# A graph attention layer: features as the stationary operand, exponentials streamed for four tiles, leaky relu as a sum and one exponential

## The diff under test

The features, with a column of ones beside them, become the stationary operand (128x65), and the transposed exponentials of four row tiles are streamed past it, 512 columns at a time. The result comes out transposed (65x512), its last row holds the row sums; it is copied to SBUF, turned back by four transposes and divided. The leaky relu is written as 0.2 s + 0.8 max(s, 0): ScalarE computes the second part with one Relu, GpSimd adds it, and one exponential in place follows. The tile buffer holds eight tiles where it held four, masks run five tiles ahead where they ran three, and a batch is prepared two ahead instead of one, with its input copied by DMA and not by GpSimd. The copies of the transposed input move from ScalarE to VectorE.

```diff
-    AHEAD = 3
+    AHEAD = 5
+    SLOPE = 0.2
+    R = D + 1
...
+        Hb = [m.sb(f"Hb{q}", [P, NT, R]) for q in range(2)]
+        Z = m.sb("Z2", [P, NT, N])
+        up = m.sb("up2", [P, 2, N])
+        mx = m.sb("mx2", [P, NT])
...
+        ET = [m.sb(f"ET{h}", [P, NT, HALF]) for h in range(2)]
+        OT = m.sb("OT2", [R, HALF])
...
-        psO = m.ps("psO", [P, NT, D])
+        psA = m.ps("psO", [R, HALF])
         psV = m.ps("psV", [P, HALF])
+        psN = psV[:, 0:4 * R].rearrange("p (t r) -> p t r", r=R)
...
-            with eng.Fori(0, B // 2 - 1) as i:
+            with eng.Fori(0, B // 2 - 2) as i:
                 unit(2 * i + 1, 1)
                 unit(2 * i + 2, 0)
-            unit(B - 1, 1, last=True)
+            unit(B - 3, 1)
+            unit(B - 2, 0, ending=True)
+            unit(B - 1, 1, ending=True, last=True)
+
...
+            @block.sync
+            def _(sp):
+                def stage(b, q):
+                    sp.dma_start(Xb[q][:, :, :], X[:, :, bass.ds(b, 1), :].squeeze(2)).then_inc(staged[q], 16)
+
+                def unit(b, q, first=False, ending=False, last=False):
+                    if not ending:
+                        sp.wait_ge(S["t_ps"], 2 * b + 2)
+                        apart(sp, c)
+                        stage(b + 2, q)
+
+                stage(0, 0)
+                stage(1, 1)
+                phases(sp, unit)
             @block.gpsimd
             def _(pool):
-                def stage(b, q):
-                    pool.tensor_copy(Xb[q][:, :, :], X[:, :, b, :]).then_inc(S["staged"], 1)
+                def join(b, q, t):
+                    g = NT * b + t
+                    pool.wait_ge(S["relu"], g + 1)
+                    pool.tensor_tensor(out=Z[:, t, :], in0=Z[:, t, :], in1=up[:, t % 2, :], op=ALU.add)\
+                        .then_inc(S["joined"], 1)
...
             @block.tensor
             def _(pe):
...
+                def transpose(b, t, first=False):
                     g = NT * b + t
...
+                    pe.wait_ge(S["exps"], g + 1)
+                    for k in range(2):
+                        if not (first and t == 0):
+                            pe.wait_ge(S[f"ev{k}"], g)
+                        for j in range(4):
+                            end = pe.transpose(psE[k][:, cols(j)], Z[:, t, cols(4 * k + j)], ident[:, :])
+                        end.then_inc(S["transposed"], 1)
+
+                def attend(b, q, half, quarter, early=False):
+
+                    if quarter == 0:
+                        if half:
+                            for k in range(2):
+                                pe.wait_ge(S[f"ev{k}"], NT * (b + 1))
+                        else:
+                            for k in range(2):
+                                pe.wait_ge(S[f"ev{k}"], NT * b + 4)
+                        if not early:
+                            pe.wait_ge(S["ot"], 2 * b + half)
+                    for j in (2 * quarter, 2 * quarter + 1):
+                        last = pe.matmul(psA[:, :], Hb[q][:, j, :], ET[half][:, j, :], start=(j == 0), stop=(j == NT - 1))
+                    if quarter == 3:
+                        last.then_inc(S["o_ps"], 1)
+
+                def turn(i):
+                    pe.wait_ge(S["ot"], i + 1)
+                    for t in range(4):
+                        last = pe.transpose(psN[:, t, :], OT[:, cols(t)], ident[0:R, 0:R])
+                    last.then_inc(S["on_ps"], 1)
+
+                def unit(b, q, first=False, ending=False, last=False):
+                    for t in range(NT):
+                        transpose(b, t, first)
+                        if t >= 4:
+                            attend(b, q, 0, t - 4, first)
+                        elif not first:
+                            attend(b - 1, 1 - q, 1, t)
                         if t == 0 and not first:
...
+                            pe.wait_ge(S["o1"], 2 * b - 2)
+                            turn(2 * b - 2)
+                        if not ending:
+                            if t == 1:
+                                if not first:
+                                    pe.wait_ge(S["o1"], 2 * b - 1)
+                                else:
+                                    pe.wait_ge(S["v"], 1)
+                                prepare_x(b + 2, q, 0)
+                            if t == 2:
+                                prepare_x(b + 2, q, 1)
                             if t == 3:
...
+                                pe.wait_ge(S["masked"], NT * (b + 1))
+                                prepare_e(b + 2, q)
+                        if t == 5 and not last:
+                            if not ending:
+                                pe.wait_ge(S["e1"], b + 3)
+                            else:
+                                pe.wait_ge(S["o1"], 2 * b - 1)
+                            prepare_v(b + 1, 1 - q)
+                        if t == 6 and not first:
+                            if not last:
+                                pe.wait_ge(S["v"], b + 2)
+                            else:
+                                pe.wait_ge(S["o1"], 2 * b - 1)
+                            turn(2 * b - 1)
+
+                prepare_x(0, 0, 0)
+                prepare_x(0, 0, 1)
+                prepare_e(0, 0)
+                pe.wait_ge(S["e1"], 1)
+                prepare_x(1, 1, 0)
+                prepare_x(1, 1, 1)
+                prepare_e(1, 1)
+                pe.wait_ge(S["e1"], 2)
                 prepare_v(0, 0)
-                prepare_e(0, 0, True)
                 phases(pe, unit)
-                attend(B - 1, 1, NT - 1)
+                for t in range(4):
+                    attend(B - 1, 1, 1, t)
+                pe.wait_ge(S["o1"], 2 * B - 2)
+                turn(2 * B - 2)
+                pe.wait_ge(S["o1"], 2 * B - 1)
+                turn(2 * B - 1)
             @block.scalar
             def _(act):
...
-                def exps(b, q, t, early=False):
+                def rise(b, q, t, early=False):
+
                     g = NT * b + t
-                    r = t % 4
-                    act.wait_ge(S["bias"], g + 1)
+                    act.wait_ge(S["masked"], g + 1)
                     if not early:
                         act.wait_ge(S["joined"], g - 1)
...
+                    act.activation(up[:, t % 2, :], Z[:, t, :], ACT.Relu, bias=e1[q][:, t:t + 1],
+                                   scale=(1.0 - SLOPE) / SLOPE).then_inc(S["relu"], 1)
+
+                def exps(b, q, t):
+                    act.wait_ge(S["bias"], 2 * b + t // 4 + 1)
+                    act.wait_ge(S["joined"], NT * b + t + 1)
+                    act.activation(Z[:, t, :], Z[:, t, :], ACT.Exp, bias=nb[:, t:t + 1]).then_inc(S["exps"], 1)
...
+                def evict(b, t, early=False):
+                    g, half = NT * b + t, t // 4
+                    act.wait_ge(S["transposed"], 2 * g + 1)
+                    if t % 4 == 0 and not early:
+                        act.wait_ge(S["o_ps"], 2 * b + half - 1)
+                    act.activation(ET[half][:, 0:4, cols(t % 4)], psE[0][:, :].rearrange("p (j n) -> p j n", n=P), ACT.Copy)\
+                        .then_inc(S["ev0"], 1)
+
+                def unit(b, q, first=False, ending=False, last=False):
+                    for t in range(NT):
+                        rising, tile = later(b, q, t, 3, last), later(b, q, t, 1, last)
+                        if tile:
+                            exps(*tile)
+                        if rising:
+                            rise(*rising)
+                        evict(b, t, first)
+                        if t == 5 and not last:
+                            copy_v(b + 1, 1 - q, first)
+                        if t == 7 and not first:
                             exp_o(b - 1)
...
+                act.wait_ge(S["ones"], 2)
+                copy_v(0, 0, True)
+                for t in range(2):
+                    rise(0, 0, t, early=True)
+                rise(0, 0, 2)
+                exps(0, 0, 0)
...
             @block.vector
             def _(dve):
+                def copy_t(b, q, half):
+                    dve.wait_ge(S["t_ps"], 2 * b + half + 1)
+                    dve.tensor_copy(Tb[q][:, cols(half, HALF)], psV[0:D, :]).then_inc(S["t"], 1)
+
+                def copy_o(i, early=False):
+                    dve.wait_ge(S["o_ps"], i + 1)
+                    if not early:
+                        dve.wait_ge(S["on_ps"], i)
+                    dve.tensor_copy(OT[:, :], psA[:, :]).then_inc(S["ot"], 1)
+
...
+                def mask(b, q, t, early=False):
...
+                    dve.tensor_tensor_reduce(out=Z[:, t, :], in0=psS[q][:, :],
+                                             in1=neg[:, t, :], scale=SLOPE, scalar=LOWEST, op0=ALU.add, op1=ALU.max,
+                                             accum_out=mx[:, t:t + 1]).then_inc(S["masked"], 1)
+
+                def bias(b, q, half, early=False):
+
```

(114 more changed lines are left out.)

145 lines of the change are left out of this document (16 added, 129 removed).

## What the kernel has to compute

```python
def _L3_gnn_ref(h, adj, W, a):
    Wh = jnp.einsum('bnf,of->bno', h, W)
    e1 = Wh @ a[:F_OUT]
    e2 = Wh @ a[F_OUT:]
    e = jax.nn.leaky_relu(e1[:, :, None] + e2[:, None, :], negative_slope=0.2)
    att = jnp.where(adj[None, :, :] > 0, e, NEG)
    att = jax.nn.softmax(att, axis=-1)
    h_prime = jnp.einsum('bij,bjo->bio', att, Wh)
    return jax.nn.elu(h_prime)
...
x = _layernorm(x + _L3_gnn_ref(x, adj, L3_gnn_W, L3_gnn_a), axis=-1)
```

## The kernel as it stood

| what | value |
|---|---|
| time, median of 3 runs (lowest to highest) | 3682.37 us (3678.33 to 3684.62) |
| profiled execution, its span | 3679.44 us, 3677.6 us |
| last layer: first mask starts, last division by the row sums starts | 3356.2 us, 3650.0 us |
| the first of the eight divisions starts | 3403.5 us |
| in 3400 to 3440 us: busy TensorE, VectorE, ScalarE | 36.88, 34.70, 26.55 us of 40 |
| one masked tile on VectorE, one exponential on ScalarE | 1219 ns, 1148 ns |
| one copy out of PSUM, VectorE and ScalarE | 687 ns, 578 ns |

### One profiled run, no edit

One profiled execution on the slowest core, in us unless ns is written; L12 is line 12 of the kernel. 1 busy time (PEld: TensorE's weight loads), 2 busy tenths in 40 slices (PEclk: granted clock), 3 DMA queues, 4 the chain that ended last, 5 costly groups with the idle time before them and its releaser, 6 DMA issues. The chain is left out here.

```text
span 3677.6 us, 57084 instructions
## 1 busy us (share of the span) xinstructions
PE 3058.5 (83%) x14520; PEld 1582.7 (43%) x14520; DVE 2678.1 (73%) x4518; ACT 2419.6 (66%) x2987; POOL 1833.8 (50%) x982
## 2 busy tenths in 40 slices
PE   8886999999984888888888888888887869995996
PEld 5561222222342444444444444444444534444886
DVE  1347999999626888888888888888887971116777
ACT  1236888888624888888888888888876750103664
POOL 0006999999502777777776777777760010001001
PEclk9567999999855999999999999999998989996887
DMA  3105777777402988898888888888990010000000
GB/s 115 33 17 143 203 202 202 203 201 200 137 0 35 181 169 171 169 172 170 170 171 169 171 169 171 170 171 169 171 170 1 0 48 0 0 0 1 1 0 23
DMA packets 1133242, 429.05 MB, mean 117 GB/s; under 512 B 1095873, under 2 KB 1096961, under 8 KB 1132545
## 3 DMA queue, kind: packets, MB, share of 16 engines
q1 hardware_dynamic: 1133184, 428.34, 54.9%
HBM read 155.54 MB, written 4.19 MB: 43 GB/s over the span
## 5 line engine op out<-in xcount | busy, mean ns | idle before, releaser
L1167 POOL TENSOR_TENSOR Ln<-Z,Hn 128x1024 f16<-128x1024 f32 x512 | 1091.8, 2132 | 460.8 <-ACT Hn L1325 457.4
L1315 ACT ACTIVATE Z<-Z,nb,TS 128x1024 f32<-128x1024 f32 x512 | 632.0, 1234 | 225.2 <-DVE nb L1384 225.2
L1374 DVE CUSTOM_DVE_ANT_0 Z<-psS,neg 128x1024 f32<-128x1024 f32 x512 | 623.7, 1218 | 77.7 <-PE psS L1212 62.1
L713 POOL TENSOR_TENSOR X<-elu,cc 128x1024 f32<-128x1024 f32 x256 | 619.9, 2422 | 50.3 <-DVE elu L774 37.5
L1325 ACT ACTIVATE Hn<-Z 128x1024 f16<-128x1024 f32 x512 | 541.2, 1057 | 53.2 <-ACT Z L1315 42.2
L1212 PE MATMUL psS<-XT,GT 128*128 (+1 forms) x2048 | 528.7, 381 | 15.7 <-DVE GT L1395 14.2
L739 PE MATMUL psA<-X,SUM 128*64 128x512 f32 x1024 | 495.1, 607 | 4.9 <-ACT gT L805 4.3
L1229 PE MATMUL psAtt<-EL,XP 128*128 128x512 f16 x1024 | 388.6, 380 | 0.0
L1228 PE MATMUL psAtt<-EH,XP 128*128 128x512 f16 x1024 | 388.3, 379 | 0.1
L774 DVE SCALAR_TENSOR_TENSOR elu<-psXe,elu 128x1024 f32<-128x1024 f32 x256 | 313.5, 1225 | 48.8 <-ACT psXe L800 48.8
L766 DVE SCALAR_TENSOR_TENSOR v<-hT,aggP,psB 128x1024 f32<-128x1024 f32 x256 | 325.4, 1272 | 20.9 <-PE psB L730 20.9
(11 more groups left out here) (290 smaller groups left out, 4863.6 us busy)
## 6 DMA issues: line engine op xcount, KB each, us to landing
cc<-coef_rows SPq DMA_DIRECT2D x512, 256.0 KB, 4.0
adjT<-in_adjT SPq DMA_DIRECT2D x2, 4096.0 KB, 19.8
EH<-Hn SPq DMA_TRANSPOSE x512, 3.3
EL<-Ln SPq DMA_TRANSPOSE x512, 3.3
adjn<-in_adj SPq DMA_DIRECT2D x8, 512.0 KB, 3.6
xTi<-in_xT SPq DMA_DIRECT2D x4, 512.0 KB, 8.0
xT_batch<-in_xT SPq DMA_DIRECT2D x8, 256.0 KB, 3.6
coef_rows<-cT SPq DMA_DIRECT2D x8, 256.0 KB, 2.9
```

The source lines that it names most:

```text
L713: pool.tensor_tensor(out=y[:, k, :], in0=el[:, k, :], in1=cc[:, k, :], op=ALU.mult)\
L1167: pool.tensor_tensor(out=Ln[:, r, :], in0=Z[:, r, :], in1=Hn[:, r, :], op=ALU.subtract)\
L1315: act.activation(Z[:, r, :], Z[:, r, :], ACT.Exp, bias=nb[:, r:r + 1], scale=TS[q][:, 0:1], accum_out=rs[q][:, t:t + 1]).then_inc(S["exps" ...
L1374: dve.tensor_tensor_reduce(out=Z[:, r, :], in0=psS[t % 2][:, :], in1=neg[:, t, :], scale=1.0, scalar=LOWEST, op0=ALU.add, op1=ALU.max, acc ...
```

## Expected

TensorE, at whatever clock it is granted, was taken to bound the last layer. Batches near full clock take 29 us off, start and tail put back about 9 us: about 20 us off, 3662 us, range 3640 to 3688 us.

## Measured

New time over old: 0.9937, so faster.

The changed kernel takes 3659.49 us (median of 4 runs, 3656.82 to 3660.53); the kernel before took 3682.52 us beside it (4 runs, 3678.33 to 3684.62). The ratio is 0.9937, 95% interval 0.9925 to 0.995.

The account below looks back on a forecast made before the run.

Parts of the forecast that it names:

- TensorE's clock: Last layer: TensorE's work per batch hardly changes, but most of the stage runs near full clock, some 31 us a batch.
- The gain per batch: Last layer's batches: 35.2 us each falls to some 31 us, 7 x (35.2 - 31), 29 us off in all.
- What the start gives back: Preparing two batches before the first mask, waiting for four masks before the first exponential, and a longer tail: about 9 us back.
- Why the clock holds: Last layer: longer streams, like layer 2's 512 columns at clock 1.00, and buffers taking the waits away keep it near full.
- The other engines stay below TensorE: Last layer: VectorE loses a maximum, ScalarE keeps two wide passes, GpSimd's sum costs about 2.6 us a tile, 20 a batch.
- The other side: Last layer: waits between four engines leave TensorE gaps, clock stays at its mean, 3692 us; chance of over 0.2% slower 0.16.

## Looking back

### Why the prediction was right

**The forecast and the measured time.** 3662 us was forecast, in a range of 3640 to 3688 us, and 3659.5 us was measured for 3682.5 us before. The main cause is the one that was forecast: TensorE's clock. At full clock its work for a batch is as large as before, but the granted clock in the 40 us stretches from 3400 to 3600 us, 0.74 to 0.96 before, is 0.96 to 1.00, and a batch takes 31.05 us where it took 35.2 us. At the lower level TensorE spent 58 of these 200 us before and 7 after; half of the difference, 26 us, is an estimate of what the clock gave back there. Within the kernel before, a batch with the clock down for about 3.5 us took 32.9 us and one with it down for about 20 us took 40.6 us. One edit to the kernel before shows the cause: streaming the same 64 feature columns twice in every attention matmul, with half of the row tiles overwritten and left out of the result, it took 3652.6 us. It computes twice the products and is 30 us faster, with the clock at 0.96 to 1.00. A form of it that loses nothing took 3665.1 us, with the clock at 0.91 to 0.96.

**The gain per batch: right.** Forecast were 31 us a batch and 7 x 4.2 = 29 us in all. A batch in the middle took 31.05 us, and from the first transpose to the last division the layer took 33.5 us less.

**What the start gives back: too small.** The forecast gave 9 us for the start and the tail. The first transpose alone comes 15.1 us later after the layer's begin (38.0 us for 22.8). Two batches are prepared ahead of the first mask, at a clock of 0.50, and the second takes 10.7 us there. With batch 0's masks put ahead of it, the kernel took 3652.1 us, 7.4 us less. The two errors, 4.5 us too little gain and 6 us too little loss, nearly cancelled, so by luck the total came closer than its terms.

**Why the clock holds: the reason given was only half right.** The prediction gave longer streams and fewer waits. The streams' length alone is not it: with the 512-column passes cut into passes of 128 columns the changed kernel took 3659.9 us, into passes of 64 columns 3663.9 us, with the clock at 0.95 or above in both from 3400 to 3600 us. Fewer waits are not it either: from 3380 to 3620 us TensorE waited 13.9 us in the kernel before and 20.3 us in the changed one. What the runs tell apart is the pairing. In the kernel before and in the changed one the clock falls in or behind the narrow matmuls that prepare the next batch. With an attention that streams 64 columns behind each load of 128 (0.119 us a pass at full clock) it then stayed down for about 3.5 to 20 us. With 128 columns behind a load of 128 (the run that took 3652.6 us), or 64 behind a load of 65 (0.066 us a pass, the run that took 3663.9 us), it was back after about 3.5 us each time from 3400 to 3600 us. The change makes the narrow features the loaded operand and the wide exponentials the streamed one; what in this pairing the clock answers to is not shown. The Trainium skill, "TensorE: Matmul & The Clock Gate", section "HAM oscillation — how this bites in real kernels", puts a falling clock down to gaps in which TensorE waits. The run with masks four tiles ahead agrees in kind (its clock fell right behind waits of 2.08 us, to 0.91 in a window of 40 us, and it took 3675.0 us); the kernel before does not, since its clock fell and stayed down while the trace had TensorE busy for 3.00 of 3.00 us.

**The other engines stay below TensorE: right, but with little to spare.** GpSimd's sum takes 2.36 us a tile where 2.6 us were forecast. But with the new attention the parts need each other. With the new attention and the old softmax the clock was 0.91 to 1.00 and the kernel took 3684.1 us, no faster than before: ScalarE waited 26.3 us for VectorE's bias, and TensorE 22.9 us for ScalarE's copies. With the new softmax and the old attention it took 3720.3 us at a clock of 0.54 to 0.85. With masks four tiles ahead instead of five it took 3675.0 us. So the buffers and the moved sum earn nothing of their own; they let the four engines keep pace with the new attention at full clock. The old attention didn't need them: with its columns streamed twice, the kernel before took 32.0 us a batch with the old softmax and buffers.

**The other side, the clock at its old mean and 3692 us, did not come about in the whole change.** Where the old attention stayed beside the new softmax, the kernel was slower still (3720.3 us), but not through gaps in TensorE, as this way had it: TensorE was busy for 38 to 40 of every 40 us, at a clock below the old mean.

Not settled is why the old attention with the new softmax has a lower clock (0.54 to 0.85) than the kernel before, although its attention matmuls are the same.

### What to carry to other kernels

Where TensorE bounds a stage, read the granted clock in windows of a few microseconds before counting instructions: two kernels with the same busy TensorE differed here by 4 us in 35. If the clock stays low under narrow streams behind wide weight loads, try swapping the operands so that the narrow one is loaded; streaming more columns, even useless ones, is a cheap test of whether the clock is the cause. And look at what a deeper pipeline puts ahead of the first result: half of the start's 15 us came back by changing the order alone.

### What the runs showed of the hardware that was not expected

TensorE got faster by doing more: 128 columns streamed for 64 took 30 us off one kernel and 66 us off another (3720.3 to 3654.5 us).

Neither busy time of TensorE shows the difference. The Trainium skill, "Trainium Kernel Development and Optimization", section "Performance Expectations", calls matmul busy time a bad metric for how close a kernel is to its limit, and the busy share of the weight loads a good one. The first half agrees with these traces. The second does not help here: from 3480 to 3520 us the loads were busy for 34.39 us of 40 in the kernel before, at a clock of 0.74, and for 34.10 us in the changed kernel with its streams cut into passes of 128 columns, at 1.00.

A tiny VectorE operation can wait for GpSimd. The first bias operation on 128x4 values takes 0.16 us by itself and 0.71 us in the mean; at 3384.01 us in the changed kernel it took 2.10 us and ended at 3386.11 us, where GpSimd's sum, begun at 3383.74 us and 2.34 us long, ended too (3386.08 us). The same holds for all nine of the sixteen that took over 0.2 us: each ended within 0.03 us of a GpSimd sum. The Trainium skill, "GPSIMD Engine Reference", section "Key points", says that the two engines share SBUF interfaces and that VectorE's instructions with two SBUF inputs contend for them; this trace agrees. The masks (1.21 us) and the copies out of PSUM (0.69 us) ran beside GpSimd's sums unchanged.
